# Laying out a gather kernel's inputs on the host, with ten picked tables, spread ids, pieces and a warm-up

**Trace summary.** How to read it: one execution, slowest core, us unless ns; L and a number is a source line. 1 busy time by engine, 2 the same in 40 slices (tenths; PEclk the granted TensorE clock), 3 DMA queues, 4 the chain that set the end, 5 groups by cost and what they waited for, 6 DMA issues and landing times.

```text
span 115.5 us, 3554 instructions
## 1 busy us (share of the span) xinstructions
PE 93.3 (81%) x1505; PEld 77.7 (67%) x1505; DVE 61.0 (53%) x168; ACT 42.3 (37%) x84; POOL 75.6 (65%) x77
## 2 busy tenths in 40 slices
PE   0269999999993049999868499699969799699892
PEld 0146778887872047887657399688959679598880
DVE  6389989979984059779202522214550173403521
ACT  5223358568540093464051016013540154301222
POOL 7788777778777787878776776777777774000000
PEclk9999999999999755999999959999999999999999
DMA  2999999999988222111121221222121222000000
GB/s 22 242 272 238 223 238 271 251 232 204 241 227 204 81 66 62 26 48 45 37 60 51 53 67 45 51 67 53 45 72 47 51 64 55 0 6 6 6 3 0
DMA packets 6043, 11.65 MB, mean 101 GB/s; under 512 B 2171, under 2 KB 3207, under 8 KB 6027
## 3 DMA queue, kind: packets, MB, share of 16 engines
q1 hardware_dynamic: 3035, 5.91, 21.3%
q0 software_dynamic: 2176, 4.46, 16.1%
q10 hardware_dynamic: 816, 1.05, 3.9%
HBM read 11.41 MB, written 0.00 MB: 99 GB/s over the span
## 4 chain that ended last, share of the span: by engine, by line
PE 58%; DMA 20%; DVE 9%; issue 5%; SPq 3%; ACT 3%; ACTq 1%; DVEq 0%
DMA hot_tab<-in_tbl 20%; PE h_ps L310 18%; PE h_ps L384 11%; PE gram_ps L343 9%; PE turn_ps L326 6%; PE zt_ps L395 4%; PE h_own L395 3%; PE h_ps L358 3%; DVE onehot L551 3%; SPq L237 2%; PE zt_ps L403 2%; DVE VT L222 1%; DVE h L587 1%; ACT VT L475 1%; DVE low L559 1%
## 5 line engine op out<-in xcount | busy, mean ns | idle before, releaser
L276 POOL DMA_INDIRECT emb<-in_tbl,idx x68 | 73.4, 1079 | 20.6 <-issue 19.4
L310 PE MATMUL h_ps<-onehot,high 125*128 125x512 f32 x76 | 23.0, 453 | 7.5 <-ACT high L471 6.3
L551 DVE TENSOR_SCALAR onehot<-ids_all 128x512 fp32r<-128x512 f16 x76 | 27.2, 427 | 3.4 <-ACT ids_all L464 3.4
L310 PEld LDWEIGHTS h_ps<-onehot,high 125*128 125x128 f32 x76 | 15.8, 217 | 11.0 <-issue 7.8
L310 PE MATMUL h_ps<-onehot,low 125*128 125x512 f32 x76 | 19.6, 402 | 0.0
L343 PE MATMUL gram_ps<-VT 128*27 128x27 f32 x1024 | 12.5, 192 | 6.3 <-DVE VT L222 3.1
L310 PEld LDWEIGHTS h_ps<-onehot,low 125*128 125x128 f32 x76 | 14.6, 196 | 4.2 <-DVE low L559 1.2
L475 ACT COPY VT<-h_ps 128x512 f32<-128x512 f32 x9 | 10.9, 1210 | 16.4 <-PE h_ps L310 16.4
L343 PEld LDWEIGHTS gram_ps<-VT 128*27 128x27 f32 x1024 | 10.6, 104 | 9.1 <-issue 6.1
L559 DVE TENSOR_TENSOR low<-hot_tab,high 125x1024 fp32r<-125x1024 f32 (+1 forms) x9 | 11.4, 1271 | 5.7 <-ACT high L471 5.7
L384 PE MATMUL h_ps<-ZT,w_pair 128*128 128x128 f32 x96 | 13.8, 292 | 0.0
(11 more groups left out here) (41 smaller groups left out, 70.0 us busy)
## 6 DMA issues: line engine op xcount, KB each, us to landing
hot_tab<-in_tbl SPq DMA_DIRECT2D x7, 448.0 KB
hot_tab<-in_tbl SPq DMA_DIRECT2D x2, 560.0 KB
emb<-in_tbl,idx POOLq DMA_INDIRECT x68, 3.3
w_dense<-in_W_top ACTq DMA_DIRECT2D x2, 256.0 KB, 8.5
w<-in_W_top ACTq DMA_DIRECT2D x1, 512.0 KB, 18.9
hot_tab<-in_tbl SPq DMA_DIRECT2D x7, 52.0 KB
dense_sb<-in_r_dense_proj SPq DMA_DIRECT2D x1, 256.0 KB, 4.3
hot_tab<-in_tbl SPq DMA_DIRECT2D x2, 65.0 KB
```

Of the source, the lines that this page charges most:

```text
L276: pool.indirect_dma_start(emb[:, t % 2, f, :], None, tables[f], bass.IndirectOffsetOnAxis(idx[:, t, f:f + 1], 0)).then_inc(gathered[t % 2] ...
L310: last = pe.matmul(acc, w, onehot[0:HOT_P, h % 2, k, :], start=(part == 0 and k == 0), stop=(part == 1 and k == n - 1))
L551: dve.tensor_scalar(onehot[:, h % 2, k, :], ids_all[:, h % 2, :], float(k), None, ALU.is_equal).then_inc(onehot_ready, 1)
```

**Old kernel.**

| What | Value |
|---|---|
| time, median of 3 runs (lowest, highest) | 115.99 us (115.09, 116.73) |
| time of the profiled execution, and its span | 117.4 us, 115.5 us |
| busy PE, DVE, ACT, POOL | 93.3, 61.0, 42.3, 75.6 us |
| packets, moved | 6043, 11.65 MB |

**Task.**

```python
e = jnp.stack([tbl_0[ids[:, 0]], ..., tbl_25[ids[:, 25]]], axis=1)          # 512 x 26 x 128
all_vecs = jnp.concatenate([dense[:, None, :], e], axis=1)                  # 512 x 27 x 128
interactions = jnp.einsum('bnd,bmd->bnm', all_vecs, all_vecs)
rows, cols = np.triu_indices(27, k=1)
h = jnp.concatenate([dense, interactions[:, rows, cols], dense], axis=1)    # 512 x 607
h = jnp.maximum(h @ W_top1 + b_top1, 0.0)                                   # 607 x 512
h = jnp.maximum(h @ W_top2 + b_top2, 0.0)                                   # 512 x 256
y = h @ W_top3                                                              # 256 x 1
```

**Modification.** The host lays the inputs out: ids of the hot tables as rows, ids of the gathered ones by partition, the dense input transposed, hot tables padded to a multiple of 256 rows, and all weights and biases in one array with one row per partition. Ten tables are picked (128 rows a chunk, 8 or 10 chunks), 16 are gathered and turned in four groups of four. The ids of the first two tables are spread by one matmul each, those of the others by a broadcasting DMA, and ScalarE casts them to 16 bits up to two tables ahead of their use. The low part is made in pieces of two chunks. TensorE runs ten 128x128 matmuls at the start.

```diff
-HOT = (1, 4, 5, 12, 14, 16, 25, 2, 3)
-HOT_P = 125
-SPRAY_P = 112
-GROUPS = (4, 4, 4, 3, 2, 1)
+HOT = (1, 4, 5, 12, 14, 16, 25, 2, 3, 7)
+GROUPS = (4, 4, 4, 4)
+LOW_CHUNKS = 2
+WARM = 5
+SPREAD = 2
+IDS = 4
...
+    def by_act(i):
+        return i < NG or i % 2 == 0
...
         def _(sp):
-            sp.dma_start(idx[:, 0, :], ids[0:P, :]).then_inc(first_ids_in, DMA)
-            sp.dma_start(idx[:, 1:, :], ids[P:, :].rearrange("(t p) f -> p t f", p=P)).then_inc(other_ids_in, DMA)
             for h, f in enumerate(HOT):
+                if h >= SPREAD + IDS:
+                    sp.wait_ge(ids_copied, h - IDS + 1)
+                if h >= SPREAD:
+                    sp.dma_start(ids_wide[:, h % IDS, :], hot_ids_in[h:h + 1, :].to_broadcast([P, B])
+                                 ).then_inc(ids_wide_in[h], DMA)
                 if h >= TABS:
-                    sp.wait_ge(low_ready, h - TABS + 1)
-                n = chunks[h]
-                for p0, p1 in ((0, SPRAY_P), (SPRAY_P, HOT_P)):
-                    sp.dma_start(hot_tab[p0:p1, h % TABS, 0:n * D], ...).then_inc(hot_in[h], DMA)
-                if h == 0:
-                    sp.dma_start(dense_sb[:], dense.rearrange("(t p) d -> p t d", p=P)).then_inc(dense_in, DMA)
...
-                for row, k, n in w1_runs[max(h - TABS, 0) * len(w1_runs) // (NH - TABS):
-                                         max(h - TABS + 1, 0) * len(w1_runs) // (NH - TABS)]:
-                    sp.dma_start(w1_pair[k % P:k % P + n, k // P, :], W1[row:row + n, :]).then_inc(w1_pair_in, DMA)
+                    sp.wait_ge(low_ready, first_low[h - TABS + 1])
+                sp.dma_start(hot_tab[:, h % TABS, 0:chunks[h] * D],
+                             tables[f].rearrange("(p k) d -> p (k d)", k=chunks[h])).then_inc(hot_in[h], DMA)
+                if h == 1:
+                    sp.dma_start(denseT[:], denseT_in).then_inc(dense_in, DMA)
...
         def _(pool):
-            pool.memset(w1_pair[:], 0.0).then_inc(w1_zero, 1)
...
         def _(pe):
+            def warm():
+                for _ in range(WARM):
+                    pe.matmul(h1_ps[:, 1, 0, :], ident[:], ident[:], start=True, stop=True)
...
             def spread_ids(h):
-                for t in range(T):
-                    last = pe.matmul(ids_ps[:, t, :], hot_ids[:, h, t:t + 1].to_broadcast([P, P]), ident16[:],
-                                     start=True, stop=True)
-                last.then_inc(ids_spread, 1)
+                pe.matmul(ids_ps[h][:].rearrange("p t b -> p (t b)"), ident16[0:SPREAD, h:h + 1].to_broadcast([SPREAD, P]),
+                          hot_ids16[:], start=True, stop=True).then_inc(ids_spread, 1)
...
             def pick(h):
...
+                for k in range(n):
+                    if h == 0:
+                        pe.wait_ge(high_ready, 1 if k < n // 2 else 2)
+                    elif k == 0:
+                        pe.wait_ge(high_ready, h + 2)
+                    pe.wait_ge(onehot_ready, first_chunk[h] + k + 1)
+                    pe.matmul(acc, high[:, h % 2, k * D:(k + 1) * D], onehot[:, h % 2, k, :],
+                              start=(k == 0), stop=False)
+                for k in range(n):
+                    if k % LOW_CHUNKS == 0:
+                        pe.wait_ge(low_ready, first_low[h] + k // LOW_CHUNKS + 1)
+                    last = pe.matmul(acc, low[:, h % 2, k * D:(k + 1) * D], onehot[:, h % 2, k, :],
+                                     start=False, stop=(k == n - 1))
...
+            warm()
...
+            for h in range(SPREAD):
+                spread_ids(h)
+            warm()
             for h in range(NH):
-                if h < NH - 1:
-                    spread_ids(h + 1)
                 pick(h)
-                if 2 <= h < NG + 2:
-                    turn(0, h - 2)
+                if 3 <= h < NG + 3:
+                    turn(0, h - 3)
...
                     turn(t + 1, 3)
-                    turn(t + 1, 4)
                 layer1_pairs(t, 2)
-                if ahead:
-                    turn(t + 1, 5)
...
         def _(act):
             def copy_ids(h):
+                if h < SPREAD:
+                    act.wait_ge(ids_spread, h + 1)
+                    src = ids_ps[h][:].rearrange("p t b -> p (t b)")
+                else:
+                    act.wait_ge(ids_wide_in[h], DMA)
+                    src = ids_wide[:, h % IDS, :]
+                if h >= IDS:
+                    act.wait_ge(onehot_ready, first_chunk[h - IDS + 1])
...
+            def place_dense():
+                act.wait_ge(dense_in, DMA)
+                act.copy(VT[:, :, 0], denseT[:]).then_inc(dense_placed, 1)
...
+            act.dma_start(hot_ids[:], hot_ids_in[0:SPREAD, :]).then_inc(hot_ids_in_sem, DMA)
+            act.dma_start(idx[:], idx_in.rearrange("p (t f) -> p t f", t=T)).then_inc(idx_in_sem, DMA)
...
             copy_ids(0)
+            round_high(0)
+            copy_ids(1)
+            copy_ids(2)
             for h in range(NH):
                 if h < NH - 1:
-                    copy_ids(h + 1)
                     round_high(h + 1)
+                if h == 0:
+                    place_dense()
+                if h + 3 < NH:
+                    copy_ids(h + 3)
                 if h == 1:
-                    act.dma_start(w1_dense[:, 0, :], W1[0:D, :]).then_inc(w1_dense_in, DMA)
-                    act.dma_start(w1_dense[:, 1, :], W1[D + NPAIR:, :]).then_inc(w1_dense_in, DMA)
-                    act.dma_start(w2[:], W2.rearrange("(c p) o -> p c o", p=P)).then_inc(w2_in, DMA)
+                    act.dma_start(w_all[:], w_in_all).then_inc(w_in, DMA)
                 copy_picked(h)
-                if 2 <= h < NG + 2 and h % 2 == 0:
-                    copy_turned(0, h - 2)
+                if 3 <= h < NG + 3:
+                    copy_turned(0, h - 3)
...
         def _(dve):
             def split(h):
...
-                dve.tensor_tensor(low[:, h % 2, w], hot_tab[:, h % TABS, w], high[:, h % 2, w].bitcast(F32),
-                                  ALU.subtract).then_inc(low_ready, 1)
+                dve.wait_ge(high_ready, 2 if h == 0 else h + 2)
+                for c in range(0, chunks[h], LOW_CHUNKS):
+                    w = slice(c * D, (c + LOW_CHUNKS) * D)
+                    dve.tensor_tensor(low[:, h % 2, w], hot_tab[:, h % TABS, w], high[:, h % 2, w].bitcast(F32),
+                                      ALU.subtract).then_inc(low_ready, 1)
...
-            dve.memset(gram_ps[:], 0.0).then_inc(psum_zero, 1)
...
             for h in range(NH):
                 split(h)
-                if h >= 4 and h % 2 == 0:
-                    copy_turned(0, h - 3)
+            dve.memset(gram_ps[:], 0.0).then_inc(psum_zero, 1)
+            dve.wait_ge(w_in, DMA)
...
                     copy_turned(t + 1, 3)
                 relu1(t)
-                if ahead:
-                    copy_turned(t + 1, 5)
```

More of the change, by code:

```diff
@@ L37, with pair_layout, build @@
 DMA = 16
-HOT = (1, 4, 5, 12, 14, 16, 25, 2, 3)
-HOT_ROWS_MAX = 2048
-HOT_P = 125
-SPRAY_P = 112
-GROUPS = (4, 4, 4, 3, 2, 1)
-RECT_ROWS = (3, 3, 3, 3, 3, 3, 4, 4)
-def build(nc, dense, ids, tables, W1, b1, W2, b2, W3, out):
-    B, D = dense.shape
+HOT = (1, 4, 5, 12, 14, 16, 25, 2, 3, 7)
[4 more added lines that the diff above has]
+IDS = 4
+RECT_ROWS = (3, 3, 3, 3, 3, 3, 4, 4)
+def pair_layout(NV):
+    rects, place = [], 0
+    for i, n in enumerate(RECT_ROWS):
+        a0 = sum(RECT_ROWS[:i])
+        rects.append((a0, a0 + n, place))
+        place += n * (NV - a0 - 1)
+    return rects, place
+def build(nc, idx_in, hot_ids_in, denseT_in, w_in_all, tables, H1, H2, out):
+    D, B = denseT_in.shape
     NF = len(tables)
@@ L56, in build, with act_copies, dve_copies @@
     T = B // P
-    H1, H2 = W2.shape
     C1, C2 = H1 // P, H2 // P
     CH = C1 // 2
-    NPAIR = NV * (NV - 1) // 2
     GB = Q // 2
-    assert D == P and W1.shape[0] == 2 * D + NPAIR and sum(RECT_ROWS) == NV - 1 and B == BANK
+    assert D == P and sum(RECT_ROWS) == NV - 1 and B == BANK
     NH = len(HOT)
-    chunks = [tables[f].shape[0] // HOT_P for f in HOT]
+    chunks = [tables[f].shape[0] // P for f in HOT]
     KM = max(chunks)
     first_chunk = [sum(chunks[:h]) for h in range(NH + 1)]
-    assert all(tables[f].shape[0] == n * HOT_P <= HOT_ROWS_MAX for f, n in zip(HOT, chunks))
+    assert all(n % LOW_CHUNKS == 0 for n in chunks)
+    first_low = [n // LOW_CHUNKS for n in first_chunk]
     widths = sorted(set(chunks))
-    assert len(widths) == 2
-    turned_v = [v for v in range(NV) if v - 1 not in HOT]
+    turned_v = [v for v in range(1, NV) if v - 1 not in HOT]
+    NS = len(turned_v)
     groups = [turned_v[sum(GROUPS[:q]):sum(GROUPS[:q + 1])] for q in range(len(GROUPS))]
     NG = len(groups)
-    assert sum(GROUPS) == len(turned_v) and NG == 6 and NH == 9
+    assert sum(GROUPS) == NS and NG == 4
+    slot = {v: i for i, v in enumerate(turned_v)}
```

(171 more changed lines are left out.)

79 lines of the change are left out of this document (18 added, 61 removed).

**Estimate beforehand.** The prediction took transfers to bound the front, before Gram. It added 59 us to Gram, 53.4 behind it and 0.5 outside the span, stated as 112.5 us, range 108 to 117.

**After the run.** Faster: a run takes 3.7% less time than it did.

| What | Before | After |
|---|---|---|
| time, median of 4 runs (lowest, highest) | 116.15 us (115.09, 116.73) | 111.66 us (111.02, 112.51) |
| ratio of after to before, 95% interval | | 0.9628 (0.9522 to 0.9734) |
| span of the profiled execution | 115.5 us | 109.3 us |
| Gram starts at, and from there to the end of the span | 58.70, 56.8 us | 52.42, 56.9 us |
| first and last gather issued at | 3.14, 96.00 us | 6.14, 90.23 us |

The kernel is faster, and the predicted 112.5 us is within a microsecond. The fourth row says that it got there another way: the front gained 6.3 us where none was forecast, and the part behind it gained nothing where 3.4 us were. Ratios compare undisturbed runs alone, while the medians of the experiments take in runs of a slower state too, so a ratio need not be the quotient of two medians.

What follows compares the result with a forecast made beforehand.

Steps and rivals of the forecast that it cites:

- The tenth table would land near 51.5 us: Front: 9.8 MB on the hardware queues at 200 GB/s, left of some 245 by the gathers, end near 51.5 us.
- the 59 us that the sum gave: Front's end: after the tenth table near 51.5 us, cast 1.3, twenty matmuls 4.8 and copy 1.2; Gram near 59 us.
- The front gains nothing, Gram near 59 us: Stretch before Gram: nine tables' stall is traded for a tenth table; Gram starts near 59 us, against 58.70 before.
- VectorE's own pace: Front: VectorE alone, with one-hots and low pieces begun at an estimated 5.5 us, would allow Gram at 56 us.
- The uneven row runs of `W1` make the stall of before: Front: one table's last rows land late behind uneven weight pieces; VectorE's subtraction sat idle 5.69 us.
- The blocks behind the front gain 1.1 us each, 3.4 in all: Four batch blocks from Gram on: shorter waits at three block changes and two transposes fewer save 3.4 us of 56.8.
- their 46 GB/s: Front: gathers, seven of 64 KB in 10 us, take about 46 of some 245 GB/s from the other transfers.
- The last term, 0.5 us outside the span: Added to the front and the part behind it: 0.5 us of the time lies outside the span.
- The three terms, 59, 53.4 and 0.5: Whole kernel: Gram's start at 59 us, 53.4 us behind it, 0.5 us outside the span; given as about 112.5 us.
- The other case that the prediction priced, at 109 us: Whole kernel: much faster, 109 us, if the transfers keep up and VectorE sets the pace; no separate chance given.

**Why the prediction came out right, and which of its steps were wrong.**

The main cause of the measured gain is in the gathers: the tenth picked table takes four of 68 gathers out of GpSimd's stream, and the end of the changed kernel waits for the end of that stream. The last gather was issued at 96.00 us before and at 90.23 after, 5.8 us sooner, and the profiled span fell by 6.2 us (the median time by 4.5). Four gathers less at 1.39 us each are 5.5 us; the rest ran at 1.335 us apart instead of 1.386, another 3.2; and 3.0 were given back because the ids landed later, so that the first gather began at 6.14 instead of 3.14 us.

With 68 gathers a shorter front brought nearly nothing: with nine tables picked and all else changed, it was 5.1 us shorter still and the kernel took 0.9924 of the time before (0.9628 with ten). With 64, two different gains on TensorE's side let it through: the changed kernel with the uneven weight transfers put back, whose front was no shorter than before, took 0.9652, and the kernel before with even weight transfers and one table's gathers left out took 0.9449. Whether four gathers fewer alone would do was not tried, nor what the warm-up matmuls and the smaller pieces of the low part add by themselves.

Step by step:

- The tenth table would land near 51.5 us, as all transfers share some 245 GB/s: wrong. They moved at 392 GB/s from 9 to 15 us and were done by 36 us. What had held them down was the cut of each table load at partition 112. Putting the cut back alone brought 392 down to 238 GB/s and the table rows' packets from a median of 159 to 249 ns, close to the 232 GB/s and 255 ns of before; Gram then started at 60.02 us, near the 59 us that the sum gave. The sum took a full share of the transfer engines for a limit of their speed; it was one of the way the loads were cut.
- The front gains nothing, Gram near 59 us: wrong by 6.6 us, as a consequence. Gram started at 52.42 us, 6.3 us sooner, with VectorE busy without a gap from 5.32 to 49.88 us. VectorE's own pace was put at 56 us, with four low pieces at 0.42 us each, 1.68 in all; the four took 1.42 us together.
- The uneven row runs of `W1` make the stall of before: right. With three even transfers in their place, and nothing else changed, Gram started at 51.73 us in the kernel before; put back into the changed kernel, the row runs held up a row of spread ids, which brought a VectorE wait of 4.96 us and Gram at 60.06 us.
- The blocks behind the front gain 1.1 us each, 3.4 in all: right as a mechanism, but the sum did not reach the end. Gram followed layer 1 without a gap at 78.53 us. From one block's Gram to the next one's, the second block took 12.27 us against 13.33 before, the forecast gain, at a granted clock of 1.00 in both. The third took 15.44 against 13.74, as its last turns waited for the last gather until 92.71 us; that took back what the first and second had gained, and Gram to end stayed at 56.9 us. With the uneven weight transfers put back, the front was late enough for no turn to wait for a gather: the second and third block took 11.92 and 12.19 us, and Gram to end 51.4 us, 5.4 less than before. Of these, 2.4 lie in the first block, where the granted clock was 0.88 before and 1.00 in that run.
- What the prediction left out is the limit of the gathers. It read their 46 GB/s as a load on the transfers and never followed them to their end, though the trace before shows the last turn at 98.88 us, about 0.4 us behind its gather's landing. That trace shows no wait of this turn: TensorE came just later than the gather. In the kernel before with the row runs evened, Gram came 7 us sooner and the time was 1.3% longer; with four gathers left out as well it was 5.5% shorter.
- The last term, 0.5 us outside the span, was too small: it is the median time before, 115.99 us, less the span of another execution, 115.5. The profiled execution before took 117.4 us, 1.9 more than its span, and the one after 1.8 more. The three terms, 59, 53.4 and 0.5, also add up to 112.9 and not to 112.5.

So the total came out by luck: the front was 6.6 us shorter than forecast, the part behind it 3.5 longer and the time outside the span 1.3 longer. The other case that the prediction priced, at 109 us, was that the transfers keep up and VectorE sets the pace. That is what happened in the front; the gathers kept the rest.

The gathers' late start was a cost of the change itself. With their ids loaded first and nothing else altered, the first gather began at 2.70 us and the kernel took 0.9204 of the time before, against 0.9628.

On the uneven runs, the page "DMA: Bandwidth & Descriptors" of the Trainium skill (the section on why a DMA increments its semaphore by 16) says that a transfer uses the largest number of engines up to 16 that divides the outer dimension of both its sides, each posting its own increment. The records agree: counted by this rule, the table queue before should have 523 four-byte packets, and it has 523. By it the runs of 17, 19, 19 and 23 rows each use one engine; the records do not name the engine, so which one lagged is not shown.

On the cut, the page "SBUF — State Buffer" of the Trainium skill (the part on the DMA port swizzle) gives each of 16 ports eight partitions. By the rule quoted for the uneven runs, a transfer of 112 partitions goes to 16 engines, seven partitions each, which is no whole port. That fits the slower packets; no run here shows the ports themselves.

**What to carry to other kernels.**

Follow every stream to its last item, not only those on the chain: an engine that issues one thing every 1.3 us for 90 us can be a limit even where nothing waits for it yet, and a shorter front then shows only that limit. Speeding up one of two limits that lay within half a microsecond of each other gained nothing here and cost 1.3%: TensorE, waiting for gathers, fell to half clock. Take a full share of the transfer engines as time in use, not as their speed, and try a load as one transfer of all 128 partitions before cutting it: the cut at 112 took the rate from 392 to 238 GB/s here. A late transfer also holds up whatever its reader's program has behind it: a late row of ids kept ScalarE from rounding a table.

**What was not expected of the hardware.**

- From 9 to 15 us, with the transfer engines equally full (shares of 1.05 and 1.06), all transfers together moved 238 GB/s when each table load was cut into 112 and 16 partitions, and 392 GB/s when it was one load of 128. The gathers' packets of 4 KB slowed too (median 194 ns in the changed kernel, 248 with the cut).
- A transfer of 32 KB of ids, issued at 1.31 us on the second queue while two table loads were being issued on the first, took 4.6 us to land; as the first on the table queue it let the gathers begin 3.4 us sooner, and the whole kernel was 4% shorter.
- With even weight transfers in the kernel before, TensorE was busy 3.94 of the 8 us from 88 to 96 us, waiting for gathers, at a mean granted clock of 0.73. The clock then read 0.50 from 96 to 104 us, though TensorE was fully busy in the last 4 of them.
